# A two-of-eight mixture-of-experts stage: tokens chosen and stored in eight groups instead of all at once

## The chip, the core and the metric

The program runs on one core of a Trainium2 chip. The time is the device time of one execution in microseconds (us), so lower is better. Names of engines: PE is the matrix engine (PEld its weight loads), DVE the vector engine, ACT or ScalarE the activation engine, POOL the GpSimd engine, SP the engine that only issues transfers. Tiles are 128 partitions high; a "tile" of tokens is 128 of the 4096 tokens.

## What is computed

Four residual layers on `x` (8 x 512 tokens of 256 numbers). The change lies in the second, which the reference writes as a sum over all experts:

```python
probs = softmax(x @ gate_w.T); w, idx = top_k(probs, 2); w = w / sum(w)
combine = zeros((T, E)).at[arange(T)[:, None], idx].add(w)
for e in range(8):
    g, u = split(x @ gate_up_proj[e].T, 2)
    acc += combine[:, e][:, None] * (silu(g) * u @ down_proj[e].T)
```

`x` there is the layer-normalised stream, T is 4096, the hidden width 1024.

## The kernel before

The kernel is written engine by engine: every block gives each engine its own instruction list, and waits on semaphores tie them together. A block ends when all engines have reached its end. The blocks in order are `feature_attention`, `route`, `experts`, `cross_attention`, and two for the self-attention.

`route` works on 32 tiles of 128 tokens. DVE normalises each tile into `xn`; PE transposes it and multiplies it with the gate weights (`gate_tile`, L408), with ScalarE copying the transposed tile out of PSUM between the two (L437). When all 32 tiles have their logits, DVE takes them together: it finds the two best experts of each token (L480, L483), PE counts with a triangular matrix how many earlier tokens of a tile chose the same expert (L425) and how many each tile holds (L426), and DVE adds these up over tiles by doubling steps (L504), so that each token gets its row (`place`) in a table where every expert's tokens begin at a multiple of 256 rows. Then POOL issues 64 indirect transfers (L452), one for each tile and each of the two choices, which write the normalised tokens into `expert_rows` in DRAM. That table was filled with zeros before, by twenty stores on SP (L398), since the last 256 rows of an expert are not all used.

Beside this POOL loads expert 0's weights (`load_expert`) and splits them (`split_expert`, L340 and L345) into a rounded head and a remainder, both for PE; it then loads expert 1's raw weights.

`experts` takes `expert_rows` in pieces of 256 rows, expert after expert. SP loads the rows of the next piece (L567) while PE works on the last one; PE transposes them (L584), forms gate and up products (L603) and the down product (L616). `tile_at` holds where each expert's pieces begin; each engine that loops over pieces reads it into a register (`bound`, L559). POOL meanwhile splits the next expert's weights.

Of the kernel before, what the change touches and what calls it, by code (L numbers as in the profile page):

```python
# [14 lines left out]
P = 128  # L15
B, S, D = 8, 512, 256
KC = D // P
# [6 lines left out]
MAXT = NT * TOPK * P // XT + E - 1  # L24
EPS = 1e-5
# [306 lines left out]
def split_expert(pool, e, raw, parts, ones, w_in, heads_done, w_ready):  # L332
# [5 lines left out]
    pool.wait_ge(w_in, 32 * (e + 1))  # L338
# [10 lines left out]
def route(nc, io, rows, outs, x, stats, ident, before, ones, iota8, xn, weight, place, tile_at, raw, parts, w_in, heads_done, w_ready):  # L349
# [4 lines left out]
    with ExitStack() as ctx:  # L354
# [3 lines left out]
        zeros = m.sb("zeros", [P, 4 * D])  # L358
# [8 lines left out]
        scan = m.sb("scan", [P, 2, NT, E])  # L367
# [3 lines left out]
        start = m.sb("start", [P, E + 1])  # L371
        pos = m.sb("pos", [P, NT, E])
        picked = m.sb("picked", [P, TOPK, NT, E])
        placef = m.sb("placef", [P, TOPK, NT])
        wtmp = m.sb("wtmp", [P, 3, NT])
        xtp = [m.ps(f"xtp{i}", [P, KC, P]) for i in range(2)]
        lg = m.ps("lg", [P, NT, E])
        inside = m.ps("inside", [P, NT, E])
        total = m.ps("total", [P, NT, E])

        gate_in, zero_set, zeroed = m.sem("gate_in"), m.sem("zero_set"), m.sem("zeroed")
# [4 lines left out]
        both_ready, sums_ready, diff_ready, exp_ready, placed, scattered = (  # L386
            m.sem("both_ready"), m.sem("sums_ready"), m.sem("diff_ready"), m.sem("exp_ready"), m.sem("placed"), m.sem("scattered"))
        step, spare_zeroed = m.sem("step"), m.sem("spare_zeroed")
        block = ctx.enter_context(nc.Block())

        @block.sync
        def _(sp):
            sp.dma_start(gateT[:, :, :], io["gateT"].rearrange("(c p) e -> p c e", p=P)).then_inc(gate_in, 16)
            sp.wait_ge(zero_set, 1)

            per = rows.shape[0] // (4 * P)
            for i in range(per):
                sp.dma_start(rows[i * 4 * P:(i + 1) * 4 * P, :].rearrange("(p r) d -> p (r d)", p=P), zeros[:, :]).then_inc(zeroed, 16)  # L398

            sp.dma_start(outs[NT * TOPK * P:MAXT * XT, :].rearrange("(p r) d -> p r d", p=P),  # L400
                         zeros[:, 0:D].rearrange("p (a d) -> p a d", a=1).to_broadcast([P, MAXT * XT // P - NT * TOPK, D])).then_inc(spare_zeroed, 16)
            sp.wait_ge(zeroed, 16 * per)
            sp.wait_ge(spare_zeroed, 16)

        def gate_tile(pe, t):
            pe.wait_ge(xt_ready, t + 1)
            for c in range(KC):
                last = pe.matmul(lg[:, t, :], xt[:, t % 2, c, :], gateT[:, c, :], start=(c == 0), stop=(c == KC - 1))  # L408
            last.then_inc(lg_ready, 1)

        @block.tensor
        def _(pe):
            pe.wait_ge(gate_in, 16)
            for t in range(NT):
                pe.wait_ge(xn_ready, t + 1)
                if t >= 2:
                    pe.wait_ge(xt_ready, t - 1)
                for c in range(KC):
                    last = pe.transpose(xtp[t % 2][:, c, :], xn[:, t, c * P:(c + 1) * P], ident[:, :])
                last.then_inc(xtp_ready, 1)  # L420
                if t >= 1:
                    gate_tile(pe, t - 1)
            gate_tile(pe, NT - 1)
            pe.wait_ge(both_ready, 1)
            pe.matmul(inside[:, :, :], before[:, :], both[:, :, :], start=True, stop=True).then_inc(sums_ready, 1)  # L425
            pe.matmul(total[:, :, :], ones[:, :], both[:, :, :], start=True, stop=True).then_inc(sums_ready, 1)  # L426

        @block.scalar
        def _(act):
# [3 lines left out]
            for t in range(NT):  # L433
# [3 lines left out]
                act.copy(xt[:, t % 2, :, :], xtp[t % 2][:, :, :]).then_inc(xt_ready, 1)  # L437
            act.wait_ge(diff_ready, 1)
# [18 lines left out]
        def _(dve):  # L457
# [7 lines left out]

            dve.memset(eps[:, :], EPS).then_inc(eps_set, 1)
            for t in range(NT):
                last = dve.bn_aggr(mv[:, t, :], stats[:, t, :])
            last.then_inc(stats_ready, 1)
            rstd_steps(None, dve, var=None, std=std[:, :], rstd=rstd[:, :], eps=None,  # L470
                       stats_ready=None, std_ready=std_ready, rstd_ready=rstd_ready)
            dve.wait_ge(rstd_ready, 1)
            for t in range(NT):
                dve.tensor_scalar(xn[:, t, :], x[:, t, :], mv[:, t, 0:1], rstd[:, t:t + 1],
                                  ALU.subtract, ALU.mult).then_inc(xn_ready, 1)
            dve.wait_ge(lg_ready, NT)
            dve.tensor_copy(logit[:, :, :], lg[:, :, :]).then_inc(lg_out, 1)
            dve.wait_ge(lg_out, 1)
            for t in range(NT):
                last = dve.max(top[:, t, :], logit[:, t, :])  # L480
            then(last)
            for t in range(NT):
                last = dve.max_index(topi[:, t, :], top[:, t, :], logit[:, t, :])  # L483
            then(last)
            then(dve.tensor_copy(topf[:, :, :], topi[:, :, :]))
            experts = iota8[:, :].rearrange("p (a e) -> p a e", a=1).to_broadcast([P, NT, E])
            for j in range(TOPK):
                ins = dve.tensor_tensor(hot[:, j, :, :], topf[:, :, j:j + 1].to_broadcast([P, NT, E]), experts, ALU.is_equal)
            then(ins)
            dve.tensor_tensor(both[:, :, :], hot[:, 0, :, :], hot[:, 1, :, :], ALU.add).then_inc(both_ready, 1)  # L490

            dve.tensor_tensor(wtmp[:, 0, :], top[:, :, 1], top[:, :, 0], ALU.subtract).then_inc(diff_ready, 1)
            dve.wait_ge(exp_ready, 1)
            then(dve.tensor_scalar(wtmp[:, 2, :], wtmp[:, 1, :], 1.0, None, ALU.add))
            then(dve.reciprocal(weight[:, 0, :], wtmp[:, 2, :]))
            then(dve.tensor_tensor(weight[:, 1, :], wtmp[:, 1, :], weight[:, 0, :], ALU.mult))
            dve.wait_ge(sums_ready, 2)

            dve.memset(scan[:, 0, 0:1, :], 0.0)
            then(dve.tensor_copy(scan[:, 0, 1:NT, :], total[:, 0:NT - 1, :]))  # L500
            src, d = 0, 1
            while d < NT:
                dve.tensor_copy(scan[:, 1 - src, 0:d, :], scan[:, src, 0:d, :])
                then(dve.tensor_tensor(scan[:, 1 - src, d:NT, :], scan[:, src, d:NT, :], scan[:, src, 0:NT - d, :], ALU.add))  # L504
                src, d = 1 - src, 2 * d
            then(dve.tensor_tensor(counts[:, :], total[:, NT - 1, :], scan[:, src, NT - 1, :], ALU.add))

            then(dve.tensor_scalar(counts[:, :], counts[:, :], 1.0, float(XT - 1), ALU.max, ALU.add))
            then(dve.tensor_copy(tiles_i[:, :], counts[:, :]))
            then(dve.tensor_scalar(tiles_i[:, :], tiles_i[:, :], 8, None, ALU.arith_shift_right))  # L510
# [4 lines left out]
            dve.tensor_copy(tile_at[:, :], start[:, :])  # L515

            then(dve.tensor_tensor(pos[:, :, :], inside[:, :, :], scan[:, src, :, :], ALU.add))
            then(dve.tensor_scalar(start[:, :], start[:, :], float(XT), None, ALU.mult))
            first = start[:, 0:E].rearrange("p (a e) -> p a e", a=1).to_broadcast([P, NT, E])
            then(dve.tensor_tensor(pos[:, :, :], pos[:, :, :], first, ALU.add))  # L520
            for j in range(TOPK):
                ins = dve.tensor_tensor(picked[:, j, :, :], hot[:, j, :, :], pos[:, :, :], ALU.mult)
            then(ins)
            then(dve.tensor_reduce(placef[:, :, :], picked[:, :, :, :], AX.X, ALU.add))
            dve.tensor_copy(place[:, :, :], placef[:, :, :]).then_inc(placed, 1)


def experts(nc, io, rows, outs, ident, ones, tile_at, bias, flag, raw, parts, w_in, heads_done, w_ready, done_sems):

    with ExitStack() as ctx:  # L530
# [31 lines left out]
        def _(sp):  # L562
            total = bound(sp, E)

            with sp.Fori(0, sp.snap(total + 1)) as g:
# [1498 lines left out]
```

## Time and profile before

| | us |
|---|---|
| median of three runs (2334.82 to 2339.61) | 2337.15 |
| the profiled execution | 2334.33 |
| its span, from first to last instruction | 2332.0 |

Engine busy times in the span: PE 1964.8 (84%), DVE 1319.0 (57%), ACT 933.7 (40%), POOL 937.6 (40%). These are averages over six blocks with different limits, so a change in one block is read from that block alone: in what order its stretches follow, which engine works in each, and what ends the others' waits. `route` lies between 118.9 and 270.1 us of the span.

### The profile page before, as it was taken

To read this page: it belongs to the slowest core of one execution; us is meant where nothing else is said; L and a number is where in the kernel's file an instruction comes from. 1 tells how busy PE (TensorE), PEld (TensorE's weight loads), DVE (VectorE), ACT (ScalarE), POOL (GpSimd) and SP (SyncE) were. 2 spreads that over 40 slices of the span, in tenths; PEclk is the share of its full clock that TensorE was granted. 3 is DMA by queue.
4 is the path that set the end of the run, shared out by engine and by line. 5 is a ranking of instruction groups with operands and counts; after the bars stand their busy time and mean duration, and the time that the engine had idled before them with its cause. 6 is when DMAs were issued, how large, how long until landed. Compare 5 with 4: busy or idle time off the path is not lost. (4 is left out here: it accounts for less than half of the span.)

```text
span 2332.0 us, 37448 instructions
## 1 busy us (share of the span) xinstructions
PE 1964.8 (84%) x11656; PEld 1391.2 (60%) x11665; DVE 1319.0 (57%) x2199; ACT 933.7 (40%) x1579; POOL 937.6 (40%) x947
## 2 busy tenths in 40 slices
PE   4860299999999995389999999745999999999997
PEld 2660299999999995033333333533666666666664
DVE  7841145455555544479988887662455445545454
ACT  4620133333333341046666666521343334334332
POOL 0056726335533502245555333430344344434343
PEclk9955699999999997589999999757999999999999
DMA  6582233233233223324445344433343443344332
GB/s 225 207 314 105 78 126 122 79 128 122 70 124 122 68 86 113 99 79 132 131 131 132 113 114 110 141 113 82 95 108 74 106 99 87 88 98 108 86 78 72
DMA packets 159699, 266.25 MB, mean 114 GB/s; under 512 B 25431, under 2 KB 74647, under 8 KB 156307
## 3 DMA queue, kind: packets, MB, share of 16 engines
q1 hardware_dynamic: 116162, 185.05, 28.0%
q0 software_dynamic: 15328, 44.61, 5.9%
q10 hardware_dynamic: 28160, 35.99, 4.8%
q8 instruction: 26, 0.43, 0.1%
q14 instruction: 23, 0.18, 0.0%
HBM read 129.53 MB, written 79.50 MB: 90 GB/s over the span
## 5 line engine op out<-in xcount | busy, mean ns | idle before, releaser
L1207 DVE TENSOR_REDUCE ca_negmax<-ca_na 128x2 f32<-128x1024 f32 x272 | 330.6, 1219 | 42.6 <-PE ca_na L935 40.2
L1057 ACT ACTIVATE ca_pr<-ca_st 128x512 f32<-128x512 f32 x512 | 279.3, 600 | 132.8 <-PE ca_st L949 131.3
L680 DVE TENSOR_TENSOR ex_h<-ex_up,ex_sg 128x512 f32<-128x512 f32 x136 | 93.9, 691 | 306.2 <-ACT ex_sg L643 200.4
L1904 DVE TENSOR_REDUCE sa_negmax<-sa_na 128x1 f32<-128x512 f32 x272 | 174.7, 674 | 129.6 <-PE sa_na L1694 127.8
L935 PE MATMUL ca_na<-ca_k_stack,ca_q_stack 64*128 64x512 f32 x544 | 212.6, 470 | 23.6 <-DVE ca_negmax L1207 20.6
L603 PE MATMUL ex_gp<-ex_xp,moe_gu_p 128*128 128x256 f32 x1632 | 222.4, 286 | 1.7 <-DVE ex_xp L666 1.4
L949 PE MATMUL ca_st<-ca_q_stack,ca_k_stack 64*128 64x512 f32 x512 | 205.8, 462 | 18.0 <-ACT ca_pr L1057 17.4
L616 PE MATMUL ex_yp<-moe_dn_p,ex_hp 128*128 128x256 f32 x1632 | 209.9, 286 | 13.0 <-DVE ex_hp L670 12.9
L603 PE MATMUL ex_up<-ex_xp,moe_gu_p 128*128 128x256 f32 x1632 | 218.0, 283 | 0.0
L616 PEld LDWEIGHTS ex_yp<-moe_dn_p,ex_hp 128*128 128x128 f32 x1632 | 199.0, 191 | 17.7 <-DVE ex_hp L670 17.7
L603 PEld LDWEIGHTS ex_gp<-ex_xp,moe_gu_p 128*128 128x128 f32 x1632 | 206.0, 193 | 3.6 <-DVE ex_xp L666 1.8
L603 PEld LDWEIGHTS ex_up<-ex_xp,moe_gu_p 128*128 128x128 f32 x1632 | 205.8, 192 | 0.0
L340 POOL TENSOR_TENSOR moe_gu_p<-moe_gu_raw,all_ones 128x512 fp32r<-128x512 f32 x64 | 84.3, 1353 | 290.5 <-PE ex_mark L620 266.9
L1836 ACT ACTIVATE sa_pr<-sa_st 128x1024 f32<-128x1024 f32 x128 | 131.5, 1027 | 163.6 <-PE sa_st L1703 163.6
L949 PEld LDWEIGHTS ca_st<-ca_q_stack,ca_k_stack 64*128 64x128 f32 x512 | 81.7, 184 | 159.9 <-ACT ca_pr L1057 136.4
L1886 POOL TENSOR_TENSOR sa_acc<-sa_pr 128x1024 f32<-128x1024 f32 x32 | 76.4, 2387 | 247.9 <-PE sa_misc L1667 247.9
L1890 POOL TENSOR_TENSOR sa_acc<-sa_acc,sa_pr 128x1024 f32<-128x1024 f32 x64 | 152.2, 2378 | 2.5
L955 PE MATMUL ca_av<-ca_pr,ca_vw 128*32 128x512 f32 x1056 | 142.7, 615 | 6.6 <-DVE ca_vw L1263 5.7
L1710 PE MATMUL sa_av<-sa_pr,sa_vw 128*64 128x512 f32 x528 | 141.8, 617 | 0.0
L670 DVE TENSOR_TENSOR ex_hp<-ex_h,ex_hp 128x512 fp32r<-128x512 f32 x136 | 135.9, 1005 | 2.0
L643 ACT ACTIVATE ex_sg<-ex_gp 128x512 f32<-128x512 f32 x136 | 77.7, 596 | 103.8 <-PE ex_gp L603 103.4
L1914 DVE RECIPROCAL sa_rec<-sa_sumS 128x256 f32<-128x256 f32 x66 | 114.7, 1739 | 4.3 <-ACT sa_sumS L1793 4.3
(297 smaller groups left out, 3615.5 us busy)
## 6 DMA issues: line engine op xcount, KB each, us to landing
sa_q<-sa_qh SPq DMA_DIRECT2D x140, 128.0 KB
sa_k<-sa_kh SPq DMA_DIRECT2D x140, 128.0 KB
ex_raw_m<-masks ACTq DMA_DIRECT2D x34, 512.0 KB, 3.9
moe_gu_raw<-gateupT POOLq DMA_DIRECT2D x8, 2048.0 KB, 8.3
ca_k_stack<-cross_k SPq DMA_DIRECT2D x216, 64.0 KB
ca_q_stack<-cross_q SPq DMA_DIRECT2D x216, 64.0 KB
expert_rows<-rt_zeros SPq DMA_DIRECT2D x20, 512.0 KB, 15.6
cross_q<-ca_qp SPq DMA_DIRECT2D x10, 1024.0 KB, 5.1
```

The costliest lines, as they stand in the source:

```text
L603: last = pe.matmul(out[:, f, :], gu_p[e % 2][:, wr, c, col:col + P], xp[:, xr, c, :], start=(n == 0), stop=(n == 3 * KC - 1))
L616: last = pe.matmul(yp[:, i, :], hp[:, hr, f, i * P:(i + 1) * P], dn_p[e % 2][:, wr, f, :], start=(n == 0), stop=(n == 3 * FC - 1))
L670: dve.tensor_tensor(hp[:, 1, 2 * q:2 * q + 2, :], h[:, 2 * q:2 * q + 2, :], hp[:, 0, 2 * q:2 * q + 2, :].bitcast(F32), ALU.subtract).then_ ...
L935: last = pe.matmul(na[r % 2][:, i, :], q_stack[g][rows, i, t * P:(t + 1) * P], k_stack[g][rows, i, :], start=not masked, stop=True)
L949: pe.matmul(st[i][:, :], k_stack[g][rows, i, t * P:(t + 1) * P], q_stack[g][rows, i, :], start=not masked, stop=True).then_inc(st_full, 1)
L955: last = pe.matmul(av[32 * h:32 * h + 32, :], vw[:, g, t, h, :], pr[:, t % 2, h % 2 * 2 + h // 2, :], start=(t == 0), stop=(t == TB - 1), ...
L1057: act.activation(pr[:, s // HG % 2, s % HG, :], st[s % 2][:, :], ACT.Exp, scale=DK ** -0.5).then_inc(exp_done, 1)
L1207: dve.tensor_reduce(negmax[:, g % 2, 1 - r % 2, :, r // 2], na[r % 2][:, :, :], AX.X, ALU.max, negate=True).then_inc(max_done, 1)
L1710: last = pe.matmul(av[h * H:(h + 1) * H, :], vw[:, c, t, h * H:(h + 1) * H], pr[:, t, h, :], start=(t == 0), stop=(t == TB - 1), skip_grou ...
L1836: act.activation(pr[:, r, :, :], st[r % 2][:, :, :], ACT.Exp, scale=H ** -0.5).then_inc(exp_done, 1)
L1890: pool.tensor_tensor(acc[:, :, :], acc[:, :, :], pr[:, t, :, :], ALU.add).then_inc(acc_done, 1)
L1904: dve.tensor_reduce(negmax[:, par, h, t:t + 1], na[s % 2][:, :], AX.X, ALU.max, negate=True).then_inc(max_done, 1)
```

## The change

1. The choice is made in eight groups of four tiles. For each group DVE takes the logits, finds the two experts, counts the group's tokens per expert, and adds them to a running count `cum`. PE's `ranks` sums a token's rank in one accumulation of five matmuls: the triangular matrix on the group, `ones` on each earlier tile of the group, and `ones` on the running count.
2. Since the experts' counts are not known then, each expert gets a region of its own, `CAP` = 4352 rows; `target` is the row in it, and POOL scatters a group as soon as its targets stand. `expert_rows` grows from 10240 to 40448 rows. When all counts are known, `row_base` tells SP in `experts` where each expert's rows lie, and `place` (where the results stand, used later) is got by a subtraction.
3. No zeros ahead: after the counts are known SP stores 256 rows of zeros behind each expert's tokens, eight stores.
4. Expert 0's weights are loaded by SP, and split by ScalarE (heads, a copy after every second tile from tile 8) and DVE (remainders, two after each group from group 2). Expert 1's are loaded by SP when that is done.
5. In `experts` SP loops expert by expert, and reads a base and two bounds for each.

```diff
@@ route, SP
-            sp.wait_ge(zero_set, 1)
-            per = rows.shape[0] // (4 * P)
-            for i in range(per):
-                sp.dma_start(rows[i * 4 * P:(i + 1) * 4 * P, :].rearrange("(p r) d -> p (r d)", p=P), zeros[:, :]).then_inc(zeroed, 16)
+            load_expert(sp, io, 0, raw, w_in)
+            sp.wait_ge(zero_set, 1)
...
+            sp.wait_ge(w_ready, 1)
+            load_expert(sp, io, 1, raw, w_in)
+            sp.wait_ge(pads_ready, 1)
+            for e in range(E):
+                at = sp.value_load(pad_at[0:1, e:e + 1], min_val=0, max_val=(E - 1) * CAP + NT * P)
+                sp.dma_start(rows[bass.ds(at, XT), :].rearrange("(p r) d -> p (r d)", p=P), zeros[:, :]).then_inc(padded, 16)
+            sp.wait_ge(padded, 16 * E)
@@ route, PE
+            def ranks(g):
+                pe.wait_ge(both_ready, g + 1)
+                if g >= 2:
+                    pe.wait_ge(rank_out, g - 1)
+                out = rank[g % 2]
+                pe.matmul(out[:, :, :], before[:, :], both[:, g * TB:(g + 1) * TB, :], start=True, stop=False)
+                for k in range(TB - 1):
+                    pe.matmul(out[:, k + 1:TB, :], ones[:, :], both[:, g * TB + k:g * TB + k + 1, :].to_broadcast([P, TB - 1 - k, E]),
+                              start=False, stop=False, skip_group_check=True)
+                pe.wait_ge(cum_ready, g + 1)
+                pe.matmul(out[:, :, :], ones[:, :], cum[:, g:g + 1, :].to_broadcast([P, TB, E]), start=False, stop=True).then_inc(rank_ready, 1)
...
+                if t >= TB and t % TB == 2:
+                    ranks(t // TB - 1)
@@ route, ScalarE, after the copy of tile t
+                if t >= 2 * TB and t % 2 == 0:
+                    i = (t - 2 * TB) // 2
+                    w, part = pieces[i]
+                    if i == 0:
+                        act.wait_ge(w_in, 32)
+                    act.copy(part[:, 0, :], w).then_inc(piece_ready if i < len(pieces) - 1 else heads_done, 1)
@@ route, POOL
-            load_expert(pool, io, 0, raw, w_in)
-            split_expert(pool, 0, raw, parts, ones, w_in, heads_done, w_ready)
-            pool.wait_ge(w_ready, 1)
-            load_expert(pool, io, 1, raw, w_in)
-            pool.wait_ge(placed, 1)
-            pool.wait_ge(zeroed, 16 * (rows.shape[0] // (4 * P)))
-            for t in range(NT):
-                for j in range(TOPK):
-                    pool.indirect_dma_start(rows, bass.IndirectOffsetOnAxis(ap=place[:, j, t:t + 1], axis=0),
-                                            xn[:, t, :], None).then_inc(scattered, 16)
+            for g in range(NG):
+                pool.wait_ge(placed, g + 1)
+                for t in range(g * TB, (g + 1) * TB):
+                    for j in range(TOPK):
+                        pool.indirect_dma_start(rows, bass.IndirectOffsetOnAxis(ap=target[:, j, t:t + 1], axis=0),
+                                                xn[:, t, :], None).then_inc(scattered, 16)
@@ route, DVE
+            normalise(0)
+            normalise(1)
+            for g in range(NG):
+                choose(g)
+                count(g)
+                if g + 2 < NG:
+                    normalise(g + 2)
+                position(g)
+                if g >= 2:
+                    low(2 * g - 4)
+                    last = low(2 * g - 3)
+            last.then_inc(w_ready, 1)
+            dve.wait_ge(total_ready, 1)
...
+            dve.tensor_copy(pad_at[:, :], shift[:, :]).then_inc(pads_ready, 1)
@@ experts, SP
-            total = bound(sp, E)
-            with sp.Fori(0, sp.snap(total + 1)) as g:
-                sp.wait_ge(xtp_ready, g + 1)
-                sp.dma_start(xin[:, :, :], rows[bass.ts(g, XT), :].rearrange("(h p) d -> p h d", p=P)).then_inc(x_in, 16)
+            for e in range(E):
+                base = sp.value_load(row_base[0:1, e:e + 1], min_val=0, max_val=(E - 1) * CAP)
+                with sp.Fori(bound(sp, e), bound(sp, e + 1)) as g:
+                    sp.wait_ge(xtp_ready, g + 1)
+                    sp.dma_start(xin[:, :, :], rows[bass.ds(sp.snap(g * XT + base), XT), :].rearrange("(h p) d -> p h d", p=P)).then_inc(x_in, 16)
```

DVE's helpers are cut from the diff. `choose(g)` copies the group's logits out of PSUM, and does for four tiles what L477 to L490 do for 32; `count(g)` is a reduction and an addition on 8 columns; `position(g)` adds the region's start to the rank, multiplies with the two choices, reduces, and casts into `target`, which lets POOL go; `low(i)` is one subtraction on 128 x 512 numbers.

Three places show what is moved. On PE, in `route` before, the logits of the last tiles and then the two counting matmuls for all tiles (L419 is the transpose of a tile, L408 its gate, L425 and L426 count):

```order
L419 MATMUL rt_xtp<-all_ident,all_xn 128x128 x2
L408 MATMUL rt_lg<-rt_gateT,rt_xt 128x8 x4
L425 MATMUL rt_inside<-rt_both,all_before 128x256
L426 MATMUL rt_total<-rt_both,all_ones 128x256
L354 UNCONDITIONAL_BRANCH
```

And now, for the first group, where its ranks stand behind tile 6's transpose and tile 5's gate (L451 transpose, L429 gate, L438 to L443 ranks):

```order
L429 MATMUL rt_lg<-rt_gateT,rt_xt 128x8 x2
L438 MATMUL rt_rank<-rt_both,all_before 128x32
L440 MATMUL rt_rank<-rt_both,all_ones 128x24
L440 MATMUL rt_rank<-rt_both,all_ones 128x16
L440 MATMUL rt_rank<-rt_both,all_ones 128x8
L443 MATMUL rt_rank<-rt_cum,all_ones 128x32
L451 MATMUL rt_xtp<-all_ident,all_xn 128x128 x2
L429 MATMUL rt_lg<-rt_gateT,rt_xt 128x8 x2
```

The counting has moved from the end of the 32 tiles into their midst, eight times, and PE's next tile stands behind it.

On POOL, the whole of `route` before, from the zeros' memset to the branch into `experts`:

```order
L443 MEMSET rt_zeros 128x1024
L328 DMA moe_gu_raw<-gateupT 128x2x2048
L329 DMA moe_dn_raw<-downT 128x8x256
L340 ISA
L340 TENSOR_TENSOR moe_gu_p<-moe_gu_raw,all_ones 128x512 x8
L340 TENSOR_TENSOR moe_dn_p<-moe_dn_raw,all_ones 128x512 x4
L345 TENSOR_TENSOR moe_gu_p<-moe_gu_raw,moe_gu_p 128x512 x8
L345 TENSOR_TENSOR moe_dn_p<-moe_dn_raw,moe_dn_p 128x512 x4
L328 DMA moe_gu_raw<-gateupT 128x2x2048
L329 DMA moe_dn_raw<-downT 128x8x256
L452 DMA expert_rows<-all_xn,all_place 10240x256 x64
L354 UNCONDITIONAL_BRANCH
```

and now:

```order
L483 MEMSET rt_zeros 128x512
L488 DMA expert_rows<-all_xn,rt_target 40448x256 x64
L355 UNCONDITIONAL_BRANCH
L647 UNCONDITIONAL_BRANCH
L649 ISA
```

Of POOL's work the 64 scatters are left, in the same number and size.

On SP, at the start of `experts` before, up to the first load of rows (each register load of a bound is a TENSOR_LOAD with two small instructions):

```order
L561 UNCONDITIONAL_BRANCH
L559 TENSOR_LOAD all_tile_at
L559 ISA x2
L565 UNCONDITIONAL_BRANCH
L565 ISA
L567 ISA
L567 DMA ex_xin<-expert_rows 128x2x256
```

and now, for the first of the eight experts:

```order
L637 UNCONDITIONAL_BRANCH
L640 TENSOR_LOAD all_row_base
L640 ISA x2
L635 TENSOR_LOAD all_tile_at
L635 ISA x2
L635 TENSOR_LOAD all_tile_at
L635 ISA x2
L641 UNCONDITIONAL_BRANCH
L641 ISA
L643 ISA
L643 DMA ex_xin<-expert_rows 128x2x256
```

Three register loads stand ahead of the first load of rows, where one stood.

## Rows read from the trace of the kernel before

**Rows 1.** The page, busy tenths in 40 slices of the span, POOL.

```profile
POOL 0056726335533502245555333430344344434343
```

**Rows 2.** Busy time by stretch of `route` (its columns head it).

```profile
core 0: us, PE busy (x) PEld busy (x) DVE busy (x) ACT busy (x) POOL busy (x), PEclk, DMA share, GB/s
123.00:162.00 39.00, 38.12 (x192) 37.70 (x192) 10.67 (x33) 12.94 (x33) 24.56 (x21) 0.50 0.97 383
162.00:182.00 20.00, 2.12 (x5) 1.18 (x4) 17.13 (x139) 0.48 (x2) 6.58 (x8) 0.50 0.43 158
182.00:262.70 80.70, 0.00 (x0) 0.00 (x0) 0.00 (x0) 0.00 (x0) 61.48 (x64) 0.50 0.29 102
262.70:270.20 7.50, 0.01 (x1) 0.04 (x1) 0.00 (x0) 0.04 (x1) 0.00 (x0) 0.50 0.05 17
```

**Rows 3.** Waits, 117 to 290 us: waiter, releaser, total us, times, longest.

```profile
ACT ex_y L629 <- PEq L354: 98.9, 1, 98.9
```

**Rows 4.** Timeline around the scatter: start, length, instruction, idle before and releaser.

```profile
181.50 0.19 DVE L525 CAST all_place<-rt_placef 128x64 uint32<-128x64 f32 x1
182.00 1.07 POOL L452 DMA_INDIRECT expert_rows<-all_xn,all_place  x1 [13.12 <-DVE all_place L525]
...
261.70 0.96 POOL L452 DMA_INDIRECT expert_rows<-all_xn,all_place  x1 [0.30 <-issue]
```

**Rows 5.** One line, the block's end L354: ns min/median/max, first and last start.

```profile
L354 POOLq DRAIN  x1: 5622/5622/5622, 264.3 to 264.3; - x1
```

**Rows 6.** Timeline of `route`, around tile 3's gate.

```profile
128.44 0.98 PEld L408 LDWEIGHTS rt_lg<-rt_gateT,rt_xt 128*128 128x128 f32 x4
128.65 0.86 PE L408 MATMUL rt_lg<-rt_gateT,rt_xt 128*128 128x8 f32 x4
128.90 0.37 ACT L437 COPY rt_xt<-rt_xtp 128x256 f32<-128x256 f32 x1 [0.80 <-PE rt_xtp L419]
```

**Rows 7.** DVE's groups, 118 to 182 us: busy us, mean ns.

```profile
L474 DVE TENSOR_SCALAR all_xn<-all_x,rt_mv,rt_rstd 128x256 f32<-128x256 f32 x32 | 10.4, 406 | 0.0
L483 DVE FIND_INDEX8 rt_topi<-rt_top,rt_logit 128x8 uint32<-128x8 f32 x32 | 4.4, 159 | 0.0
...
L480 DVE MAX8 rt_top<-rt_logit 128x8 f32<-128x8 f32 x32 | 2.3, 152 | 0.0
```

**Rows 8.** Timeline of `experts`: splits on POOL, and instructions of 128 x 512.

```profile
270.46 9.86 POOL L340 TENSOR_TENSOR moe_gu_p<-moe_gu_raw,all_ones 128x512 fp32r<-128x512 f32 x8 [7.80 <-POOLq L354]
283.18 0.61 ACT L646 CAST ex_hp<-ex_h 128x512 fp32r<-128x512 f32 x1
284.73 1.13 DVE L670 TENSOR_TENSOR ex_hp<-ex_h,ex_hp 128x512 fp32r<-128x512 f32 x1
285.40 13.15 POOL L345 TENSOR_TENSOR moe_gu_p<-moe_gu_raw,moe_gu_p 128x512 fp32r<-128x512 f32 x8
303.78 0.68 DVE L670 TENSOR_TENSOR ex_hp<-ex_h,ex_hp 128x512 fp32r<-128x512 f32 x1
```

**Rows 9.** DMA issues, 118 to 165 us (KB, us to landing), and one line's issue ns.

```profile
expert_rows<-rt_zeros SPq DMA_DIRECT2D x20, 512.0 KB, 15.6
moe_dn_raw<-downT POOLq DMA_DIRECT2D x1, 1024.0 KB, 16.6
L398 SPq DMA_DIRECT2D expert_rows<-rt_zeros x20: 339/912/2883, 119.9 to 141.5; - x20
```

**Rows 10.** SP at the start of `experts`: one line's instructions, and the timeline.

```profile
L559 SPq TENSOR_LOAD <-all_tile_at x1: 475/475/475, 270.1 to 270.1; - x1
L559 SPq FUSED_REGOPS  x1: 189/189/189, 270.6 to 270.6; - x1
271.31 0.43 SPq L567 DMA_DIRECT2D ex_xin<-expert_rows  x1
```

**Rows 11.** `cross_attention`: indirect loads on POOL beside DVE; a stretch, and timeline.

```profile
1140.40:1150.30 9.90, 9.89 (x65) 4.10 (x64) 7.85 (x10) 7.93 (x17) 7.75 (x9) 1.00 0.89 270
975.74 1.60 DVE L1201 TENSOR_SCALAR ca_xn<-all_x,ca_mv,ca_rstd 128x256 f32<-128x256 f32 x4
976.60 0.95 POOL L1114 DMA_INDIRECT ca_got<-expert_outs,all_place  x1 [0.30 <-issue]
```

More of the change, by code:

```diff
@@ L24 @@
 MAXT = NT * TOPK * P // XT + E - 1
+CAP = NT * P + XT
 EPS = 1e-5
@@ L346, in split_expert, with route @@
     last.then_inc(w_ready, 1)
-def route(nc, io, rows, outs, x, stats, ident, before, ones, iota8, xn, weight, place, tile_at, raw, parts, w_in, heads_done, w_ready):
+def route(nc, io, rows, outs, x, stats, ident, before, ones, iota8, xn, weight, place, tile_at, row_base, raw, parts, w_in, heads_done, w_ready):
     with ExitStack() as ctx:
@@ L366, in route @@
         both = m.sb("both", [P, NT, E])
-        scan = m.sb("scan", [P, 2, NT, E])
+        held = m.sb("held", [P, NT // TB, E])
+        cum = m.sb("cum", [P, NT // TB + 1, E])
+        ecap = m.sb("ecap", [P, E])
         counts = m.sb("counts", [P, E])
@@ L411, in _, with gate_tile @@
+            load_expert(sp, io, 1, raw, w_in)
[4 more added lines that the diff above has]
+            sp.wait_ge(padded, 16 * E)
+            sp.wait_ge(spare_zeroed, 16)
         @block.tensor
         def _(pe):
+            def gate_tile(t):
+                pe.wait_ge(xt_ready, t + 1)
+                g = t // TB
+                if t % TB == 0 and g >= 2:
+                    pe.wait_ge(lg_out, g - 1)
+                for c in range(KC):
+                    last = pe.matmul(lg[g % 2][:, t % TB, :], xt[:, t % 2, c, :], gateT[:, c, :], start=(c == 0), stop=(c == KC - 1))
+                last.then_inc(lg_ready, 1)
@@ L421, in _ @@
                 if t >= 1:
[L422 to L426, printed above, removed]
+                    gate_tile(t - 1)
+                if t >= TB and t % TB == 2:
+                    ranks(t // TB - 1)
+            gate_tile(NT - 1)
+            ranks(NG - 1)
+            pe.wait_ge(cum_ready, NG + 1)
+            pe.matmul(total[:, :], ones[:, :], cum[:, NG, :], start=True, stop=True).then_inc(total_ready, 1)
         @block.scalar
@@ L464, in then, with per_expert, normalise, choose @@
                 dve.wait_ge(step, n[0])
+            def per_expert(row):
+                return row.rearrange("p (a e) -> p a e", a=1).to_broadcast([P, TB, E])
+            def normalise(g):
+                for t in range(g * TB, (g + 1) * TB):
+                    dve.tensor_scalar(xn[:, t, :], x[:, t, :], mv[:, t, 0:1], rstd[:, t:t + 1],
+                                      ALU.subtract, ALU.mult).then_inc(xn_ready, 1)
+            def choose(g):
+                ts = slice(g * TB, (g + 1) * TB)
+                dve.wait_ge(lg_ready, (g + 1) * TB)
+                dve.tensor_copy(logit[:, ts, :], lg[g % 2][:, :, :]).then_inc(lg_out, 1)
+                dve.wait_ge(lg_out, g + 1)
+                for t in range(g * TB, (g + 1) * TB):
+                    last = dve.max(top[:, t, :], logit[:, t, :])
+                then(last)
+                for t in range(g * TB, (g + 1) * TB):
+                    last = dve.max_index(topi[:, t, :], top[:, t, :], logit[:, t, :])
+                then(last)
+                then(dve.tensor_copy(topf[:, ts, :], topi[:, ts, :]))
+                for j in range(TOPK):
+                    ins = dve.tensor_tensor(hot[:, j, ts, :], topf[:, ts, j:j + 1].to_broadcast([P, TB, E]), per_expert(iota8[:, :]), ALU.is_equal)
+                then(ins)
+                dve.tensor_tensor(both[:, ts, :], hot[:, 0, ts, :], hot[:, 1, ts, :], ALU.add).then_inc(both_ready, 1)
@@ new lines, in count, with position @@
+            def count(g):
+                dve.wait_ge(both_ready, g + 1)
+                then(dve.tensor_reduce(held[:, g, :], both[:, g * TB:(g + 1) * TB, :].rearrange("p t e -> p e t"), AX.X, ALU.add))
+                dve.tensor_tensor(cum[:, g + 1, :], cum[:, g, :], held[:, g, :], ALU.add).then_inc(cum_ready, 1)
+                dve.wait_ge(cum_ready, g + 2)
+            def position(g):
+                ts = slice(g * TB, (g + 1) * TB)
+                dve.wait_ge(rank_ready, g + 1)
+                dve.tensor_tensor(pos[:, ts, :], rank[g % 2][:, :, :], per_expert(ecap[:, :]), ALU.add).then_inc(rank_out, 1)
+                dve.wait_ge(rank_out, g + 1)
+                for j in range(TOPK):
+                    ins = dve.tensor_tensor(picked[:, j, ts, :], hot[:, j, ts, :], pos[:, ts, :], ALU.mult)
+                then(ins)
+                then(dve.tensor_reduce(placef[:, :, ts], picked[:, :, ts, :], AX.X, ALU.add))
+                dve.tensor_copy(target[:, :, ts], placef[:, :, ts]).then_inc(placed, 1)
@@ L469, in _ @@
             last.then_inc(stats_ready, 1)
+            then(dve.tensor_scalar(ecap[:, :], iota8[:, :], float(CAP), None, ALU.mult))
+            dve.memset(cum[:, 0, :], 0.0).then_inc(cum_ready, 1)
             rstd_steps(None, dve, var=None, std=std[:, :], rstd=rstd[:, :], eps=None,
-                       stats_ready=None, std_ready=std_ready, rstd_ready=rstd_ready)
+                       stats_ready=stats_ready, std_ready=std_ready, rstd_ready=rstd_ready)
             dve.wait_ge(rstd_ready, 1)
-            for t in range(NT):
-                dve.tensor_scalar(xn[:, t, :], x[:, t, :], mv[:, t, 0:1], rstd[:, t:t + 1],
-                                  ALU.subtract, ALU.mult).then_inc(xn_ready, 1)
@@ L476, in _ @@
[L476 to L505, printed above, removed]
```

84 lines of the change are left out of this document (51 added, 33 removed).

## The prediction, made before the changed kernel was run

> **What bounds the kernel now.** I read the busy tenths first. POOL's row shows where it works early [rows 1], but a busy share does not say who is waited for, so I cut the choice of experts into stretches [rows 2]. The reader is to see four of them. From 123 to 162 us PE transposes and gates the 32 tiles (192 matmuls, 38.12 us busy, so 1.19 us a tile) at a granted clock of 0.50, the lower of its two levels (1.2 GHz), although PE hardly rests. From 162 to 182 us DVE alone does the choice of all tiles. From 182 to 262.7 us no engine but POOL has any work: it issues 64 scatters. Then 7.5 us pass with nothing at all. The table of waits says what that costs the others: ScalarE stands 98.9 us before the experts' first instruction [rows 3], PE and DVE nearly as long.
>
> The timeline prices the scatter. DVE's last cast ends at 181.69 us, POOL issues first at 182.00 and last at 261.70 for 0.96 us [rows 4]: 80.66 us, 1.26 us per issue, of which 0.96 us is the instruction. After the last landing POOL drains for 5.62 us [rows 5], and at 270.15 us the experts begin. Everything after that is one long chain of expert tiles and attention, so each us by which the experts begin earlier is a us of the kernel's time. The 64 issues cannot shrink; what can move is when they start.
>
> **First scatter (gain).** The first group needs only four tiles. Tile 3's gate ends at 128.65 + 0.86 = 129.51 us [rows 6]; nothing ahead of it is changed, as the new `ecap` and `cum` instructions lie beside the ScalarE table load. `choose(0)` is then, with 0.19 us for a small op as in the last cast [rows 4] and a few hundredths for each semaphore: a copy 0.2, four MAX8 at 2.3/32 = 0.07 plus the last one's length, 0.4, four index searches at 4.4/32 = 0.14, together 0.65 [rows 7], a cast 0.2, two compares 0.35, a sum 0.2: 2.0 us, until 131.5. PE, in order, comes to `ranks(0)` after two more tiles, 129.5 + 2 x 1.19 = 131.9. Its five matmuls are ten weight loads; a gate's four take 0.98 us [rows 6], so 2.45 us, until 134.35. `position(0)` is five small ops with semaphores between, 1.0 us, until 135.35, and POOL wakes 0.31 us later [rows 4]: 135.7 instead of 182.0, a gain of **46.3 us**. The bounds: 45.0 if each of DVE's dozen steps needs another 0.1 us, 47.0 if the rank matmuls cost 0.2 us a load and the small ops overlap.
>
> **The pace after that (nothing, if the cover holds).** POOL takes 8 x 1.26 = 10.1 us per group; the next group has to be placed within that. PE per group: 4 x 1.19 + 2.45 = 7.2 us. DVE per group: `choose` 2.0, `count` 0.45, four normalisations at 10.4/32 = 0.33, so 1.3 [rows 7], `position` 1.0, and from group 2 two `low` at 0.68 us [rows 8]: 6.1 us. They interlock, but PE's two tiles after `ranks` cover DVE's `position` and `low`, so I take 7.2 us a group: the last group is placed at 135.35 + 7 x 7.2 = 185.8 us, while POOL reaches it at 135.7 + 70.8 = 206.5. Cover of 20 us.
>
> ScalarE's twelve copies (0.61 us for this shape [rows 8]) fall on every second tile, into the 0.80 us in which it waits for PE [rows 6]. The first waits for the weights. Before, their second part landed 16.6 us after its issue beside twenty 512 KB stores [rows 9]; those stores are gone, and ScalarE comes to the wait some 16 us after the issue. I take nothing; up to 4 us would be hidden by POOL's cover.
>
> **What is taken off POOL and SP (nothing).** Splitting expert 0 on POOL and the twenty zero stores lay ahead of 182 us, beside work that ended later. That was their cover, and it goes; but SP and ScalarE are free then, and DVE has 3 of 10 us left per group.
>
> **SP's new tail (nothing, within 12 us).** DVE ends the last `low` at 187.2 us and signals `w_ready`; only then does SP load expert 1 and, after `pads_ready` some 1 us later, issue eight pads, each behind a register load. One such load is 0.475 + 0.19 us and some gaps, 0.84 [rows 10]; a store of zeros takes 0.91 us of issue in the middle [rows 9]. With two load issues: 1.5 + 8 x 1.75 = 15.5, and some 3 us to land: 206 us. DVE's closing chain, at most the whole 20 us of the old one [rows 2], ends by 207. POOL's last issue ends at 135.7 + 80.7 = 216.4 and its wait at 217.9. Cover of 12 us. POOL's drain and the barrier follow as before, 7.5 us.
>
> **The experts' start (loss).** SP now makes three register loads instead of one before its first load of rows. It is on the path: before, SP began at 270.13 and issued at 271.31 [rows 10], while PE had been ready. Two more at 0.84: **1.7 us**; bounds 1.3 and 2.5. At later experts the same loads lie beside some 11 us of matmuls of the tile in hand: nothing. The rows' new addresses change no transfer's size: nothing.
>
> **Sum.** The profiled execution took 2334.33 us (span 2332.0). 2334.33 - 46.3 + 1.7 = 2289.7. The median of the runs, 2337.15, stands 2.8 us above it, so I expect **2292 us**, 1.9% less. From one execution to the next 0.2%, 4.7 us, is about what can be told from no change. The forecast's own range is 2284 (the whole 5.6 us drain gone and a low run) to 2299 (late first group, SP at its upper bound, a high run).
>
> **Rivals.**
> 1. *DVE holds up POOL's issues.* Before, POOL scattered with DVE idle; now both work. What the rows show: in cross attention, in a window with eight such issues, DVE is busy 7.85 of 9.90 us and POOL 7.75 with its eight issues and one small op; and beside four normalisations of the same shape as here the next issue still takes 0.95 us and begins on the usual step [rows 11]. That speaks for no stretch. If all the same each copy, cast and normalisation held an issue for its own length, the 20 normalisations (0.41 us each [rows 7]) and 16 casts (0.19) that fall into the scatter would cost 11 us: **2303**. The Trainium skill, SBUF — State Buffer, section "Who interferes with whom", states that an exclusive port pair is shared by DVE and GpSimd, that a DVE copy, cast or tensor_scalar in a two-port mode keeps it for the whole instruction, and that GpSimd's descriptor writing then stands still. By that rule this change is bad for its own scatter; the trace above does not show it for this normalisation, which runs at 0.41 us for 256 elements.
> 2. *SP's tail ends the stage.* If a group takes more than some 8.9 us, `w_ready` comes after 199 us and SP's 19 us tail passes POOL's 217.9; each further 1 us per group costs 7. For: while POOL computes, DVE's two-input subtraction took 1.13 us instead of 0.68 [rows 8], and two `low` stretched like that give 7.2 + 0.9 = 8.1. Against: POOL here only issues. At 10.5 us a group: **2303**; at 12, 2314.
> 3. *Slower: POOL and DVE take turns.* In the experts POOL's 8 instructions take 9.86 us with DVE quiet and 13.15 beside it [rows 8]: 1.33 times. A scatter stretched so costs 27 us and leaves 18 of the gain (2319). It decides the sign at 1.26 x (80.7 + 44.6)/80.7 = 1.96 us per issue; at double, 2.5 us, the kernel needs 2292 + 81 = **2373**. Against: [rows 11].
> 4. *The change doesn't do what it says.* If POOL only began when the last group is placed, the scatter would run from 186.1 to 266.8, 4.1 later than now, and SP adds 1.7: 2343. If it began near the old point, no change. The diff's wait for `g + 1` groups speaks against it.
>
> **How the numbers follow.** Forecast 0.80. Rival 1 0.05, rival 2 0.09, rival 3 0.03 (its mild form, 2319, is counted with rivals 1 and 2), rival 4 0.03, most of it within 0.2%. Faster by over 0.2%: 0.94; within: 0.02; slower: 0.04. The range 2284 to 2310 takes in the forecast, rival 1 and the nearer part of rival 2; some 0.1 is left out.
>
> **What would show it.** Right: the first scatter near 135.7 us with DVE's `target` cast just ahead, 64 issues with 0.30 us between and no stop at a group's border, the last ending near 216.4; the experts' first instruction near 224, SP's first load of rows 2.9 us after that instead of 1.2; placed groups 7 to 8 us apart. Wrong: issues longer than 0.96 us (rival 1 or 3), POOL idle between groups, or a stage that ends with SP's wait for the pads (rival 2).

## The result and the profile after

The changed kernel took 2294.2 us (median of 8 runs, 2291.15 to 2295.79) against 2336.1 us of the kernel before on the same chip: a ratio of 0.9817, 95% interval 0.9806 to 0.9827. The profiled execution took 2295.53 us, its span 2293.8.

The stretches of `route` answer to [rows 2]:

```profile
core 0: us, PE busy (x) PEld busy (x) DVE busy (x) ACT busy (x) POOL busy (x), PEclk, DMA share, GB/s
123.00:135.65 12.65, 11.47 (x56) 11.10 (x57) 7.53 (x37) 3.14 (x9) 0.00 (x0) 0.50 0.98 350
135.65:182.90 47.25, 44.36 (x220) 44.17 (x218) 34.86 (x197) 16.44 (x37) 36.57 (x36) 0.50 0.28 99
182.90:218.70 35.80, 0.00 (x0) 0.00 (x0) 6.91 (x32) 0.23 (x1) 27.25 (x28) 0.50 0.69 249
218.70:225.80 7.10, 0.00 (x0) 0.00 (x0) 0.00 (x0) 0.00 (x0) 0.00 (x0) 0.50 0.05 18
```

In the second stretch PE, DVE and POOL all work: 36 of the 64 scatters are issued under the choice of the other groups. Only 28 are left for the third, where POOL was alone with all 64 before. ScalarE's wait for the experts, [rows 3], falls from 98.9 to 35.7 us:

```profile
ACT ex_y L707 <- PEq L355: 35.7, 1, 35.7
```

The timeline of DVE's `target` casts and POOL's first and last scatter, as [rows 4]:

```profile
135.17 0.17 DVE L546 CAST rt_target<-rt_placef 128x8 uint32<-128x8 f32 x1
...
135.65 1.21 POOL L488 DMA_INDIRECT expert_rows<-all_xn,rt_target  x1 [15.96 <-DVE rt_target L546]
...
142.00 0.17 DVE L546 CAST rt_target<-rt_placef 128x8 uint32<-128x8 f32 x1
...
148.83 0.17 DVE L546 CAST rt_target<-rt_placef 128x8 uint32<-128x8 f32 x1
...
217.71 0.96 POOL L488 DMA_INDIRECT expert_rows<-all_xn,rt_target  x1 [0.30 <-issue]
```

The first scatter starts at 135.65 instead of 182.00, and a group is placed every 6.83 us. The last issue ends at 218.67, so the 64 take 83.02 us instead of 80.66. The tile's own rows say where the 2.4 us are:

```profile
L488 POOL DMA_INDIRECT expert_rows<-all_xn,rt_target x64: 956/960/1454, 135.7 to 217.7; - x64
L546 DVE CAST rt_target<-rt_placef x8: 170/246/418, 135.2 to 182.9; 128x8 uint32<-128x8 f32 x8
its engine sat idle before it (us, times) until:
  issue: 18.9, 62
  DVE rt_target L546: 16.3, 2
```

The median issue is unchanged at 960 ns; a few last up to 1454. POOL waits for DVE only ahead of the first (15.96 of the 16.3 us): there is no stop between groups. The drain takes 5.29 us for 5.62 [rows 5], and the experts start at 225.8 instead of 270.1:

```profile
L355 POOLq DRAIN  x1: 5291/5291/5291, 220.3 to 220.3; - x1
```

There SP makes three register loads before its first load of rows, as foreseen; from the start of one to the start of the next are some 0.58 us, not 0.84 [rows 10]:

```profile
L640 SPq TENSOR_LOAD <-all_row_base x1: 274/274/274, 225.8 to 225.8; - x1
...
L635 SPq TENSOR_LOAD <-all_tile_at x2: 273/298/322, 226.4 to 227.0; - x2
```

The load of rows goes out at 228.00, 2.2 us behind the experts' start; before it was 1.2 [rows 10].

### The profile page after: what moved, and what is told of

Read it like the earlier page. It is cut to its first block and busy times, and to the rows that moved or that the text cites. A ratio compares the mean times of both kernels' runs of the same rounds, so it can differ in the third digit from the quotient of the medians.

```text
span 2293.8 us, 37804 instructions
## 1 busy us (share of the span) xinstructions
PE 1985.4 (87%) x11734; PEld 1411.4 (62%) x11743; DVE 1338.1 (58%) x2294; ACT 940.7 (41%) x1591; POOL 907.4 (40%) x919
## 5 line engine op out<-in xcount | busy, mean ns | idle before, releaser
L341 POOL TENSOR_TENSOR moe_gu_p<-moe_gu_raw,all_ones 128x512 fp32r<-128x512 f32 x56 | 75.5, 1383 | 275.5 <-PE ex_mark L698 267.9
L1027 PEld LDWEIGHTS ca_st<-ca_q_stack,ca_k_stack 64*128 64x128 f32 x512 | 81.7, 184 | 159.9 <-ACT ca_pr L1135 136.4
```

What stands on the lines that cost most here:

```text
L1027: pe.matmul(st[i][:, :], k_stack[g][rows, i, t * P:(t + 1) * P], q_stack[g][rows, i, :], start=not masked, stop=True).then_inc(st_full, 1)
```

## The experiments

Where nothing else is said, the edit is made to the changed kernel and the time stands beside the kernel before on the same chip.

**1. GpSimd splits the first expert again.**

```diff
+            split_expert(pool, 0, raw, parts, ones, w_in, 1, heads_done, w_ready)
             for g in range(NG):
                 pool.wait_ge(placed, g + 1)
```

(ScalarE's copies and VectorE's `low` are taken out.)

> The grouped scatter stays, but GpSimd splits the first expert itself ahead of its scatter, and ScalarE and VectorE have none of it. Theory (the split by ScalarE and VectorE is what lets GpSimd start at the first placed group): GpSimd's 29.6 us of splitting (137.4 to 166.9 in the profile of before) stand ahead of the first scatter, so that starts near 167 instead of 135.65, the 64 issues take about 80.7 us again since no subtraction of VectorE runs beside them, and the time is 2294 + 31.4 - 2.4 = about 2323 us. Rival (the split's place is incidental, the groups alone bring the gain): within 3 us of 2294.

2318.2 us, ratio 0.9937 (0.9917 to 0.9957).

```profile
130.82 9.98 POOL L341 TENSOR_TENSOR moe_gu_p<-moe_gu_raw,all_ones 128x512 fp32r<-128x512 f32 x8 [11.51 <-DMA moe_dn_raw<-downT]
...
160.97 1.22 POOL L483 DMA_INDIRECT expert_rows<-all_xn,rt_target  x1 [0.19 <-issue]
```

Scatter follows split at once, 25.3 us later than with the change; the 64 issues take 81.1 us. The theory holds, the rival falls. The price is 23.4 us in the traces (25.3 later, the issues 1.9 shorter; 24.0 between the medians, which come from two chips) instead of 29, since SP's load of the weights lands earlier than POOL's did and the split begins at 130.8 instead of 137.4. So of the gain of 42 us a good half hangs on the split by ScalarE and VectorE. Beside POOL's splitting many of DVE's small two-input operations stretch from 0.19 to as much as 1.3 us: the harm of rival 3, between other instructions:

```profile
147.04 1.30 DVE L520 TENSOR_TENSOR rt_hot<-rt_topf,all_iota 128x32 f32<-128x32 f32 x1
```

**2. No scatter before the last group.** `pool.wait_ge(placed, NG)` stands ahead of POOL's loop.

> GpSimd waits for the last of the eight groups before it issues the first scatter; all else is as in the change. Theory (the gain is the overlap of choosing and scattering): first scatter at about 183.4 instead of 135.65, the 64 issues 81 us, the time 2294 + 47.7 - 2 = about 2340 us, above the 2336 of before. Rival (the gain comes from elsewhere: fewer zero stores, the shorter chain to each group): at most 2310 us.

```profile
185.55 1.37 POOL L489 DMA_INDIRECT expert_rows<-all_xn,rt_target  x1 [63.62 <-DVE rt_target L547]
```

2340.0 us, ratio 1.002 (1.001 to 1.003): 0.2% slower than before, near the fourth rival's number (2343). The whole gain is the overlap; the groups and the smaller stores gain nothing by themselves.

**3. No subtractions beside the scatter.**

```diff
                     act.copy(part[:, 0, :], w).then_inc(...)
+                    low = act.copy(part[:, 1, :], w)
```

(VectorE's `low` is taken out.)

> The twelve subtractions of VectorE that make the low part of the first expert are left out; ScalarE copies the weights into the low part instead, so that part's values are not the reference's and the time is that of the route without VectorE's two-input work beside the scatter. Theory (the subtractions hold GpSimd's issues): the 64 issues take 80.7 us as before instead of 83.0, none lasts over 1.2 us behind the first, the barrier and the end come 2.3 us earlier, about 2292 us. Rival (VectorE's small operations of each group, or the normalisations, hold them): still 82.5 to 83.5 us with issues of 1.45 us in each group.

```profile
L491 POOL DMA_INDIRECT expert_rows<-all_xn,rt_target x64: 956/960/1213, 135.3 to 215.4; - x64
```

The longest issue is now the first; the 64 take 81.1 us, 1.9 less. 2290.9 us, ratio 0.9817 (0.9799 to 0.9835): the time alone doesn't part it from the change, the trace does. The subtractions are most of the 2.4 us.

**4. Constants for the first expert's base and tile.**

```diff
-                base = sp.value_load(row_base[0:1, e:e + 1], ...)
-                with sp.Fori(bound(sp, e), bound(sp, e + 1)) as g:
+                base = sp.value_load(row_base[0:1, e:e + 1], ...) if e else 0
+                with sp.Fori(bound(sp, e) if e else 0, bound(sp, e + 1)) as g:
```

> The first expert's base and first tile are constants of 0 instead of values that SyncE reads from memory at the start of the experts' stage. Theory (those reads are what SyncE's first load of rows waits for): that load is issued 1.2 us behind the barrier or less instead of 2.2, TensorE's first turn and the end come 0.9 to 1.5 us earlier, about 2293 us. Rival (the reads of the loop's later bounds or something else set it): still 2.0 us or more behind the barrier.

```profile
L635 SPq TENSOR_LOAD <-all_tile_at x1: 268/268/268, 227.9 to 227.9; - x1
```

```profile
228.84 4.47 SPq L643 DMA_DIRECT2D ex_xin<-expert_rows  x2
```

One register load is left ahead of the load of rows, which goes out 0.95 us behind the barrier instead of 2.2, and PE's first turn comes 3.7 us behind the barrier instead of 5.2: 1.5 us. 2292.7 us, ratio 0.9819 (0.98 to 0.9839): too little for the times to part it from the change, plain in the trace.

**5 and 6. Twelve more operations of VectorE: subtractions, or copies.** Between the two `low` of a group stand two more:

```diff
+                    for i in (2 * g - 4, 2 * g - 3):
+                        w, part = pieces[2 * g - 4]
+                        dve.tensor_tensor(spare[i], w, part[:, 0, :].bitcast(F32), ALU.subtract)
```

or `dve.tensor_copy(spare[i], w)`.

> VectorE makes twelve more subtractions of the same shape (weights minus head, into the next expert's part, which the split of that expert writes over later), two in each of the last six groups between the two that are there. Theory (a GpSimd issue that begins while a two-input subtraction runs waits for it): longer stretches of subtractions, some 2.5 us in each of six groups instead of 1.3, hold more or longer: the 64 issues take 84.5 to 87 us instead of 83.0 (81.1 without any), with no stop between groups, since a group then takes 8.1 us against 10.1 us of scattering; the time is 2296 to 2299 us. Rival (the hold is a fixed 0.45 us once in a group, whatever stands there): 83.0 us again, 2294 us.

> As the run with twelve more subtractions, but each of the twelve is a one-input copy of the same weights, 128x512, on VectorE. Theory (it is the second input in SBUF that holds GpSimd's issue): the 64 issues take 83.0 to 83.5 us and no new issue is longer than 1.1 us. Rival (the Trainium skill, page 'SBUF — State Buffer', section 'Who interferes with whom': a copy in the two-port mode locks GpSimd out, a subtraction doesn't hold descriptor making): the copies hold it as much as or more than the subtractions do, 84.5 us or more.

Both theories missed: the 64 issues took 82.2 us in either run, **less** than with half the work (83.0). Times 2291.9 (ratio 0.9800, 0.9781 to 0.9818) and 2293.4 (0.9809, 0.9794 to 0.9824). The timelines show why. First the change, then the run with more subtractions:

```profile
162.56 1.29 DVE L551 TENSOR_TENSOR moe_gu_p<-moe_gu_raw,moe_gu_p 128x512 fp32r<-128x512 f32 x2
163.23 1.45 POOL L488 DMA_INDIRECT expert_rows<-all_xn,rt_target  x1 [0.30 <-issue]
```

```profile
157.93 1.29 DVE L577 TENSOR_TENSOR moe_gu_p<-moe_gu_raw,moe_gu_p 128x512 fp32r<-128x512 f32 x2
158.29 1.15 POOL L490 DMA_INDIRECT expert_rows<-all_xn,rt_target  x1 [0.30 <-issue]
159.14 0.68 DVE L553 TENSOR_TENSOR moe_gu_p<-moe_gu_raw,moe_gu_p 128x512 fp32r<-128x512 f32 x1
```

In the first the issue begins 0.07 us into the second of two subtractions, with 0.62 us of it left, and lasts 0.49 us too long. In the second it begins 0.36 us into one, with 0.32 left, and lasts 0.19 too long; the two subtractions behind don't matter. Over the runs, the issue's length above the 956 ns of an undisturbed one goes with what is left of the VectorE operation in which it **begins**, and with whether that operation has only just begun, ns:

| operation at the issue's start | left of it | issue longer by |
|---|---|---|
| subtraction 128x512 | 619 | 498 |
| copy 128x512, rounding cast | 341 | 211 |
| normalisation 128x256 | 257 | 133 |
| reduction (TENSOR_REDUCE) | 451 | 5 |
| copy out of PSUM, 128x32 | 165 | 4 |
| normalisation 128x256, 107 ns after its start | 325 | 6 |
| subtraction 128x512, 13 ns after its start | 722 | 4 |

With a subtraction, copy or normalisation the issue is held until 0.12 to 0.13 us before that one operation ends; the 211 ns behind a copy show that no second input is needed. The last two rows are the exception: the issue goes through when the operation has only just begun. In the traces of the change and of runs 1 to 11, 16 issues that began 0.02 to 0.13 us into a normalisation, with 0.32 to 0.40 us of it left, were 0 to 6 ns longer; from 0.14 us on a normalisation held them. The issue 13 ns into a subtraction is run 8's, and there the first of the two subtractions took 0.735 us instead of 0.684:

```profile
176.98 1.34 DVE L556 TENSOR_TENSOR moe_dn_p<-moe_dn_raw,moe_dn_p 128x512 fp32r<-128x512 f32 x2
177.00 0.96 POOL L493 DMA_INDIRECT expert_rows<-all_xn,rt_target  x1 [0.30 <-issue]
```

More work shifted the groups, and the issues fell elsewhere.

**9. A test of this: each subtraction in two halves.** It also has the additions of runs 7 and 8.

```diff
+                for lo in range(0, 4 * P, 2 * P):
+                    last = dve.tensor_tensor(part[:, 1, lo:lo + 2 * P], w[:, lo:lo + 2 * P], ...)
```

> As the version with both additions (constants for the first expert, TensorE kept at work), and each of VectorE's twelve 128x512 subtractions is cut into two of 128x256. Theory (an issue that begins while a VectorE operation on SBUF runs is held until 0.12 to 0.13 us before that one operation ends, and not by the ones behind it, as the issues of the runs so far fit: 0.62 us left of a subtraction gave 0.50 us, 0.26 us left of a normalisation 0.13): a subtraction of half the size lasts some 0.4 us, so no issue behind the first is longer than 1.25 us, and the 64 issues take 81.5 to 82.5 us instead of 83.0; the time is within 1 us of the version with both, 2287 to 2289 us. Rival (it is the stretch of subtractions that holds, or something fixed in each group): issues of 1.4 us stay, 83 us.

```profile
L493 POOL DMA_INDIRECT expert_rows<-all_xn,rt_target x64: 956/960/1223, 137.7 to 218.4; - x64
```

The 64 issues take 81.7 us, none over 1.22. An issue with 395 ns of a half left was 267 longer. 2287.7 us, ratio 0.9788 (0.9773 to 0.9803). All three forecasts came, and the rival's 1.4 us didn't. The rule as it was put has the exception above, in this run too: two issues that began 3 and 11 ns into a half, with 456 and 457 ns of it left, were 4 and 5 ns longer.

**7, 8, 10 and 11. TensorE at work in its idle stretch, alone and together with run 4's constants.** PE idles 43.45 us before the experts, and its granted clock is 0.50 (1.2 GHz) there and in their first matmuls:

```profile
225.87 0.45 PE L665 MATMUL ex_xtp<-all_ident 128*128 128x128 f32 x1 [43.45 <-PEq L355]
```

```diff
+            for n in range(36):
+                if n == 24:
+                    pe.wait_ge(padded, 16 * E)
+                pe.matmul(busy[:, :], ident[:, :], xn[:, 0:2, :], start=True, stop=True)
```

and sixteen transposes into `mark` ahead of `pe.wait_ge(x_in, 16)` in the experts. Run 8 joins this with run 4's constants; 11 is run 8 again, 10 the change itself.

> TensorE gets work whose result nothing reads: 36 matmuls of 128x512 behind its last one in the route (12 of them once the pads have landed) and 16 transposes ahead of its first turn of rows in the experts' stage. Theory (the first tile's matmuls are slow since the granted clock fell while TensorE idled some 40 us): the first twelve matmuls of gate and up take about 1.5 us instead of 2.73 and the second twelve 1.44 instead of 1.9 to 2.56, and the end comes 1.3 to 2.5 us earlier, about 2292 us. Rival (it is something else in the start, such as the first weights being read): 2.7 us again.

> The constants of the first expert's base and tile together with TensorE's extra work in its idle stretch. Theory (the two gains are in series: SyncE's reads 1.2 to 1.5 us, the clock 1.3 to 2.5 us): about 2290.5 us, ratio 0.9795 to 0.981. Rival (one hides the other, or both are lost at a later wait): 2292.5 us or more.

> The change as it is, beside the versions with additions on one chip. Theory and rival alike: 2294 us, ratio 0.981 to 0.9825, the 64 issues in 83.0 us; if the additions are worth what the two traces gave (SyncE's reads 1.4 us, the clock 1.3 to 2.3 us), it stands 2.5 to 6 us above the version with both.

> The version with both additions once more, beside the change itself. Theory (the additions are worth 2.5 to 4 us together): 2288 to 2291 us, the first twelve matmuls of gate and up in 1.54 us again. Rival (its 2288 us came from its chip): within 1 us of the change.

| run | first, second twelve matmuls of gate and up, from the first start to the next twelve's, us | time, us | ratio (95%) |
|---|---|---|---|
| 7 PE at work | 2.30, 2.17 | 2290.8 | 0.9796 (0.9781 to 0.9811) |
| 8 with constants | 1.54, 1.44 | 2288.2 | 0.9783 (0.9769 to 0.9797) |
| 10 the change | 2.73, 1.68 | 2293.7 | 0.9822 (0.9807 to 0.9837) |
| 11 = 8 again | 1.54, 1.44 | 2287.0 | 0.9784 (0.9766 to 0.9802) |

Run 7 reached only part of what was expected. Its granted clock, and then that of run 11:

```profile
230.00:234.00 4.00, 1.51 (x9) 0.88 (x7) 0.69 (x1) 0.58 (x1) 4.00 (x4) 0.87 0.37 101
234.00:238.00 4.00, 4.00 (x21) 4.00 (x22) 0.00 (x0) 1.88 (x2) 4.00 (x4) 0.57 0.65 194
```

```profile
226.00:230.00 4.00, 3.97 (x20) 3.73 (x21) 1.40 (x2) 0.26 (x1) 3.66 (x3) 0.59 0.45 148
230.00:234.00 4.00, 2.60 (x22) 2.36 (x21) 0.69 (x1) 2.41 (x3) 4.00 (x5) 1.00 0.45 139
234.00:238.00 4.00, 4.00 (x36) 4.00 (x35) 0.91 (x2) 1.16 (x3) 4.00 (x4) 1.00 0.16 62
```

In run 7 the clock rose and fell again; PE waited for rows and was busy for 1.51 of the 4 us in between. With SP's load 1.2 us earlier (runs 8 and 11) the turn follows the transposes, and the clock stays up. From 226 to 230 us it was 0.50 in runs 7 and 8 in spite of the 36 matmuls before, so what these add to the transposes is not shown: no run has either alone. Runs 8 and 11 came out below what was expected of them (2290.5, and 2288 to 2291). The medians of runs 10 and 11, on one chip, lie 6.7 us apart, though their intervals nearly touch (0.9807 and 0.9802). Not all of it is shown to be the additions' work: in the two profiles, which lie 6.7 us apart too, 0.8 us of that is ahead of the experts' start and 1.7 at the very end, in the length that run 12 looks at. From the experts' start to their second tile's first activation the traces give 3.8 us (32.9 against 29.1), and 4.7 to the first exponential of cross attention. This version, and run 9 with it, is the fastest measured.

**12. The kernel before, profiled again.**

> The kernel before, profiled once more, for the stages behind the route. In its first profile 160.6 us lie between the last exponential of cross attention and the first of self attention, and 27.3 us behind the last; in ten of the eleven profiles with the change, or parts of it, that ran so far (and in the first one) it was 163.2 to 165.1, in one 160.1, and the end took 27.3 or 28.95. Theory (two lengths that any kernel shows from one execution to the next, as the clock rises earlier or later): any of 160 to 165 and either of 27.3 and 28.9. Rival (the change makes the start of self attention 4 us slower): 160.6 again.

160.4 and 27.3 us: the rival's number, which the theory allows too. So the kernel before had 160.6 and 160.4 in its two profiles, and the kernels with the change, or parts of it, 160.1 once and 163.2 to 165.1 eleven times; the end took 27.3 to 27.4 in five of these twelve and 28.9 in seven. One program has shown either length (run 8: 160.1, run 11: 164.7). Nothing in these stages was edited. The granted clock goes part of the way: from 141 to 147.7 us behind cross attention's last exponential it was 1.00 in the first profile of the kernel before, and 0.50 in that of the change:

```profile
1614.40:1621.10 6.70, 5.78 (x29) 3.18 (x30) 0.98 (x2) 1.13 (x2) 0.00 (x0) 1.00 0.28 65
```

```profile
1570.60:1577.30 6.70, 6.03 (x26) 4.89 (x27) 0.00 (x0) 1.17 (x2) 0.00 (x0) 0.50 0.53 118
```

In run 8, the short one, it was 1.00 there too; but in run 5 it was 0.98 over the same stretch, and that run took 164.2. Why the kernels with the change mostly draw the longer one stays open, and with two profiles of the kernel before the rival is not ruled out.

## Why the prediction came out as it did, point by point

- **First scatter.** 135.65 us for the 135.7 forecast, and not by errors that cancel: DVE's choice ended 0.4 us later than its sum said, but PE's two tiles ahead of `ranks` hid that, and the ranks ran from 132.0 to 134.3 for 131.9 to 134.35. Run 2 shows that this overlap is the whole gain.
- **The pace after that.** Groups came every 6.83 us (7.2 forecast), the last at 183.1 (185.8), and POOL never stopped for one. But the step took the 64 issues at 80.7 us as before, and that term was mis-sized: they took 83.02. The cause is rival 1's, at a fifth of its price (2.4 us, not 11), because an operation holds only the issue that begins in it, only for what is left, and not if it has only just begun. The rows that spoke against it ([rows 11]) showed one issue beside four normalisations, and it began with 0.11 us of one left, too little to be held. The largest share came from `low`, which the rival's sum had left out.
- **ScalarE's copies, POOL's and SP's old work: nothing.** So it was, on one condition that run 1 prices: POOL must be rid of the split, or 24 us are lost.
- **SP's tail.** Loads at 184.3, eight pads issued by 199.2, landed by 204.8 (206 forecast), 15 us ahead of POOL's wait, which ended at 220.1.
- **The experts' start.** 1.0 us later behind the barrier, not 1.7: a register load took 0.58 us there, not 0.84. Run 4 takes 1.2 us of SP's time away again.
- **Sum.** To the first gate matmul the execution was 43.3 us ahead (276.77 against 233.48) where 44.6 was forecast: 2.36 more for the issues, 0.33 less for the drain, 0.7 less for SP. Behind it 5.1 us were given back: 3.9 at the start of self attention and 1.7 at the very end, less 0.6 in the experts. That is run 12's open question, and it touches the profiled execution (2295.5 against the sum's 2289.7) more than the median (2294.2 against 2292). The median is so near partly by luck: the kernel before had a median of 2336.1 over eight runs, not the 2337.15 that the forecast stood on, so the gain between medians is 41.9 us where 45 was forecast.
- **The other rivals.** SP's tail did not end the stage; POOL and DVE did not take turns at the scatter (its 64 issues took 1.03 times as long, not 1.33); and the change does what it says.

## What to carry to other kernels

Find the engine that alone holds a stage's end, and ask what its **first** instruction needs: here four tiles of 32, not all, and that was worth 42 us although its 64 issues got no shorter. Rid it of whatever else stands ahead of it, or the earlier data waits behind that work. When two engines begin to work side by side, price their contention by chance of meeting times what is left of the operation met, and keep the operations beside it short.

## What the runs showed of the hardware

- A GpSimd indirect-DMA issue that begins while VectorE is some way into a subtraction, copy or normalisation from SBUF is held until 0.12 to 0.13 us before that ends: 0.50 us behind a two-input subtraction of 128x512 with 0.62 left, nothing behind a reduction with 0.45 left. 13 ns into a subtraction it was not held (4 ns longer with 0.72 left), and the subtraction took 0.05 us more. The Trainium skill, SBUF — State Buffer, section "Who interferes with whom", states that a reduction never contends on trn2, and that a copy, a cast or a tensor_scalar in a two-port mode blocks GpSimd; the reduction (5 ns) and the copy (211 ns) agree. The normalisation, a tensor_scalar, held issues too (133 ns), but no run shows that it was in such a mode: it took 0.41 us for 256 numbers, the copy 0.42 for 512. The section infers that a two-input tensor_tensor does not stall descriptor making, as that takes only the read interface; here it held indirect issues the longest, and the measurement decides.
- The hold goes the other way too, but not for all: `target` casts that began 0.53 us into an issue took 0.42 us instead of 0.17, and ended 0.95 us into it. The subtractions of `low` that began within an issue kept their 0.68 to 0.69 us.
- TensorE's clock can rise for a first burst and fall again in the pause behind it (0.87, then 0.57 in run 7), so work that is meant to keep it up must reach to the real work.
